# A graph network on one core: the index sort in portions between the steps of the dense first stage, and the row-table scatters in the second layer

### Which function is being tuned?

```python
deg_isqrt = max(segment_sum(ones, dst), 1) ** -0.5
# layer 0: maximum of the neighbours' rows over each source, one linear map of [H, H_neigh]
H_neigh = where(deg > 0, segment_max(H[dst], src), 0);  x += concat(H, H_neigh) @ W.T + b
# layer 1: edge network with two batch norms, summed into dst
h = relu(bn(concat(x[src], x[dst]) @ W1.T + b1));  x += segment_sum(relu(bn(h @ W2.T + b2)), dst)
# layer 2: messages with norms, leaky relu, rows scaled to length 1
msg = (h_src @ W1 + h_src * h_dst @ W2) * (norm[src] * norm[dst])
h = leaky(segment_sum(msg, dst) + h @ W1);  x += h / max(|h|, 1e-12)
# layer 3: weighted sum, two linear maps
x += relu(segment_sum(x[src] * coef, dst) @ W1 + b1) @ W2 + b2
```

### What was edited?

The barrier after the index stage is gone. The instructions of the index stage on DVE, SP and PE become generators; a step of the dense first stage runs one portion: up to eight compare steps or flips, a new portion at each turn of the layout. The turns use banks 2 and 3. After the sort, one portion of the tables' fields a step. Keys and the first ten x blocks are loaded ahead of the constants. The zeroing of the spare rows of `state` is dropped. The slots for the edge rows move from feature tiles into `hidden`. POOL gathers chunks 31 to 48 in sorted order as soon as all edge rows are stored and the sorted indices are there, the rest when the index is done. All 49 chunks of `map_ends` move into the second layer: of its 49 steps each issues one or two chunks of scatters or look-ups (65 in all, before 49); 33 chunks of look-ups are left behind the loop (before 15).

```diff
+        def sort_plan():
+            step, used, plan = -1, 0, []
+            for kind, _ in STEPS:
+                if kind == "turn" or used == 8:
+                    step, used = step + 1, 0
+                used += kind != "turn"
+                plan.append(step)
+            return plan
...
         def dense1_sync(sp):
...
+            index, kept = index_sync(sp), 4
+            edge_rows_sync(sp, 0, kept)
+            for b in range(12, BLOCKS + 12):
...
+                if b % 2:
+                    past = min(CHUNKS, kept + (2 if b // 2 - SYNC_LAG <= SORTED_AT else 1))
+                    edge_rows_sync(sp, kept, past)
+                    kept = past
+                if b % 2 and b // 2 - SYNC_LAG > SORTED_AT:
+                    next(index, None)
...
         def dense1_vector(v):
             nd = norm_d.begin("d1")
+            index = index_vector(v)
+            next(index)
...
-                              (3, lambda t: add(2 * t + 1)), (0, lambda t: nd.inverse(v, t)), (0, lambda t: nd.shift(v, t))])
+                              (3, lambda t: add(2 * t + 1)), (0, lambda t: next(index, None)),
+                              (0, lambda t: nd.inverse(v, t)), (0, lambda t: nd.shift(v, t))])
...
-            run_steps(PAIRS, [(2, lambda t: copy(2 * t)), (1, lambda t: relu(2 * t)), (0, lambda t: nd.root(a, t)),
+            run_steps(PAIRS, [(0, lambda t: sort_copy(a, t)), (2, lambda t: copy(2 * t)), (1, lambda t: relu(2 * t)),
+                              (0, lambda t: nd.root(a, t)),
...
-            run_steps(PAIRS, [(2, lambda t: product(2 * t)), (1, lambda t: turn(2 * t)), (2, lambda t: product(2 * t + 1)),
-                              (1, lambda t: turn(2 * t + 1))])
+            fields = index_tensor(p)
+
+            def index_turns(t):
+                sort_turn(p, t)
+                if t > SORTED_AT + 1:
+                    next(fields, None)
+
+            run_steps(PAIRS, [(0, index_turns), (2, lambda t: product(2 * t)), (1, lambda t: turn(2 * t)),
+                              (2, lambda t: product(2 * t + 1)), (1, lambda t: turn(2 * t + 1))])
...
-        def layer0_pool(pool, nmax, emax):
+        def layer0_pool(pool, emax):
 
             pool.wait_ge(pay_cleared, 1)
-            pool.wait_ge(map_in, 16 * (2 if N % P else 1))
-            for c in range(CHUNKS):
+            for s in range(8):
+                pool.wait_ge(e_kept[s], 16 * len(range(s, CHUNKS, 8)))
+            pool.wait_ge(fields_taken, 1)
+            for c in [*range(FREE, CHUNKS), *range(FREE)]:
+                if c == 0:
+                    pool.wait_ge(index_made, 1)
...
-            for c in range(EARLY_MAP):
-                map_ends(pool, nmax, c)
...
-        EARLY_MAP = 34
-        LATE_MAP = CHUNKS - EARLY_MAP
+        MAPS = 4 * CHUNKS // 3
...
             def map_step(c):
-                if c < LATE_MAP:
-                    map_ends(pool, nmax, EARLY_MAP + c)
-                else:
-                    find_rows(pool, nmax, c - LATE_MAP)
+                for i in range(MAPS * c // CHUNKS, MAPS * (c + 1) // CHUNKS):
+                    if i < CHUNKS:
+                        map_ends(pool, nmax, i)
+                    else:
+                        find_rows(pool, nmax, i - CHUNKS)
...
-            pool.wait_ge(engines_done, 4)
-            layer0_pool(pool, nmax, emax)
+            layer0_pool(pool, emax)
...
-            for c in range(CHUNKS - LATE_MAP, CHUNKS):
+            for c in range(MAPS - CHUNKS, CHUNKS):
                 find_rows(pool, nmax, c)
...
-            spare = state[N:N + TILES * P, :].rearrange("(c p g) d -> c p (g d)", p=P, g=G)
-            with sp.Fori(0, CHUNKS) as c:
-                sp.dma_start(spare[bass.ds(c, 1)].rearrange("o p f -> (o p) f"), zero_rows[:, :]).then_inc(spare_out, 16)
...
-            v.wait_ge(keys_in, 16 * (6 if LEFT else 3))
+            v.wait_ge(keys_in, 16 * (4 if LEFT else 2))
...
-            for kind, k in STEPS:
+            turns, at = 0, -1
+            for (kind, k), step in zip(STEPS, STEP_AT):
+                if step > at:
+                    yield
+                    if at < 0:
+                        bias_vector(v, link)
+                    at = step
```

More of the change, by code:

```diff
@@ L139, in build_gnn @@
         count_t = sb("count_t", [P, 2, 2 * P])
-        zero_rows = hidden[:, 19 * ROW + 2 * TILES * 4:][:, 0:G * XW]
+        zero_row = hidden[:, 19 * ROW + 2 * TILES * 4:][:, 0:P]
         relu_b = hidden[:, 19 * ROW + 2 * TILES * 4 + G * XW:][:, 0:P]
@@ L173, in build_gnn @@
         messages = [rows_ab[:, i] for i in range(4)]
-        e_slots = [feat_b4[:, i] for i in range(4)] + [feat_cd[:, i] for i in range(4)]
+        FREE = 31
+        assert late + 7 * ROW <= FREE * ROW and FREE + 8 < CHUNKS
+        e_slots = [hidden[:, (FREE + i) * ROW:(FREE + i + 1) * ROW] for i in range(8)]
         bn_parts = sb("bn_parts", [P, CHUNKS, 6])
@@ L180, in build_gnn @@
         bn_shift = sb("bn_shift", [P, 1])
-        PHASES = ["index", "layer0", "layer1a", "layer1b", "layer1c", "layer2", "layer3"]
+        PHASES = ["layer0", "layer1a", "layer1b", "layer1c", "layer2", "layer3"]
         engines_done = sem("engines_done")
@@ L353, in build_gnn @@
         mask_out, columns_out, table_ready = sem("mask_out"), sem("columns_out"), sem("table_ready")
+        index_made = sem("index_made")
         fields_ready, fields_turned, fields_taken = sem("fields_ready"), sem("fields_turned"), sem("fields_taken")
@@ L388, in build_gnn @@
         sort_spare = sort_a if SWAPS % 2 else sort_b
+        def sort_plan():
[6 more added lines that the diff above has]
+            return plan
+        STEP_AT = sort_plan()
+        SORTED_AT = STEP_AT[-1]
         dense_in, dense_out = sems("dense_in", 12), sems("dense_out", 4)
@@ L404, in build_gnn, with dense1_load @@
         hot_slots = [feat_a[:, 0], feat_a[:, 1], feat_cd[:, 2], feat_cd[:, 3]]
+        SYNC_LAG = 3
+        def dense1_load(sp, b):
+            n = parts_of(b)
+            sp.dma_start(x0_slots[b % 12][0:n], x_blocks[b * P:b * P + n, :]).then_inc(dense_in[b % 12], 16)
         def dense1_sync(sp):
[L407 to L412, removed]
-                if b < BLOCKS:
-                    n = parts_of(b)
-                    sp.dma_start(x0_slots[b % 12][0:n], x_blocks[b * P:b * P + n, :]).then_inc(dense_in[b % 12], 16)
+            index, kept = index_sync(sp), 4
+            edge_rows_sync(sp, 0, kept)
+            for b in range(12, BLOCKS + 12):
+                n = parts_of(b - 12)
+                wait(sp, d1_ready, b - 11)
+                sp.dma_start(state_blocks[(b - 12) * P:(b - 12) * P + n, :],
+                             rows_o[0:n, b % 4].rearrange("p g d -> p (g d)")).then_inc(dense_out[b % 4], 16)
+                if b < BLOCKS:
+                    dense1_load(sp, b)
+                if b % 2:
[4 more added lines that the diff above has]
+                    next(index, None)
+            sp.wait_ge(mask_out, 32)
+            sp.wait_ge(columns_out, 16)
             masks = mask_load(sp, 0, scanned0, mask_in0)
@@ L541, in edge_rows_sync @@
                 sp.dma_start(e_chunks[c], e_slots[s]).then_inc(e_kept[s], 16)
-        def layer0_pool(pool, nmax, emax):
+        def layer0_pool(pool, emax):
             pool.wait_ge(pay_cleared, 1)
-            pool.wait_ge(map_in, 16 * (2 if N % P else 1))
-            for c in range(CHUNKS):
+            for s in range(8):
[4 more added lines that the diff above has]
+                    pool.wait_ge(index_made, 1)
+                    pool.wait_ge(keys_out, 16 * 6)
+                    pool.wait_ge(columns_out, 16)
+                    pool.wait_ge(bias_in, 48)
                 for g in range(G):
@@ L681, in copy @@
                 nc.scalar.activation(messages[c % 4][:, :, 0:P], rows4(banks[3][:, :]), ACT.Copy).then_inc(l0_ready.sem, 1)
+            a.wait_ge(index_made, 1)
             run_steps(CHUNKS, [(0, lambda c: ne.root(a, c)), (1, relu), (3, copy)] + pick_scalar(a))
@@ L701, in product @@
                 last.then_inc(l0_mm.sem, 1)
+            p.wait_ge(index_made, 1)
             run_steps(CHUNKS, [(3, product), (2, turn)] + pick_tensor(p))
@@ L1376, in layer3_tensor, with index_sync @@
             run_steps(CHUNKS, [(4, second), (2, turn), (3, first)])
+        def index_sync(sp):
+            line_view = "(h q p) -> q h p"
+            sp.wait_ge(key_ready, 1)
+            for i in range(2):
+                sp.dma_start(key_line[i, 1:SORT + 1].rearrange(line_view, h=2, q=P),
+                             key_f[:, i, :].rearrange("q (h p) -> q h p", h=2)).then_inc(keys_out, 16)
+            sp.wait_ge(columns_ready, 1)
+            sp.dma_start(column_line[0, :].rearrange(line_view, h=2, q=P),
+                         sort_spare[:, 1, :].rearrange("q (h p) -> q h p", h=2)).then_inc(columns_out, 16)
+            sp.wait_ge(keys_out, 16 * 6)
+            for i in range(2):
```

(173 more changed lines are left out.)

3 lines of the change are left out of this document (removed).

### What does the profiler show before the change?

How to read it: one execution, slowest core, us unless ns; L and a number is a source line. 1 busy time by engine, 2 the same in 40 slices (tenths; PEclk the granted TensorE clock), 3 DMA queues, 4 the chain that set the end, 5 groups by cost and what they waited for, 6 DMA issues and landing times. The chain is left out here.

```text
span 3163.6 us, 42259 instructions
## 1 busy us (share of the span) xinstructions
PE 1831.1 (58%) x9549; PEld 1387.9 (44%) x9549; DVE 2308.6 (73%) x8951; ACT 1891.0 (60%) x5902; POOL 2094.2 (66%) x1971
## 2 busy tenths in 40 slices
PE   0111999996766355656665666574466664445443
PEld 0001666766666344444544454323356553222221
DVE  6642888886666389999999999858688885433332
ACT  0001999997666367777777777683377774222221
POOL 5767777776888876666666666730455544777777
PEclk9999999999898778888888778795688887555556
DMA  6344999985666477776666666418544442332322
GB/s 239 100 93 158 301 302 301 251 238 105 91 92 89 50 188 215 209 222 207 209 210 216 218 205 213 148 39 287 159 121 118 121 118 83 88 87 83 87 82 66
DMA packets 380358, 506.84 MB, mean 160 GB/s; under 512 B 66597, under 2 KB 195419, under 8 KB 380110
## 3 DMA queue, kind: packets, MB, share of 16 engines
q1 hardware_dynamic: 295438, 401.86, 40.8%
q0 software_dynamic: 84672, 102.29, 16.5%
HBM read 259.57 MB, written 245.95 MB: 160 GB/s over the span
## 5 line engine op out<-in xcount | busy, mean ns | idle before, releaser
L1135 POOL DMA_INDIRECT rows_ab<-state,src_row_t x392 | 393.5, 1004 | 411.5 <-SPq L1071 142.7
L866 PE MATMUL bank<-m1w,feat_a 128*128 128x128 f32 x1568 | 279.8, 337 | 158.7 <-DVE feat_b L775 103.7
L866 PEld LDWEIGHTS bank<-m1w,feat_a 128*128 128x128 f32 x1568 | 265.5, 250 | 224.0 <-issue 147.7
L711 POOL DMA_INDIRECT state<-rows_ab,end_t x196 | 304.4, 1553 | 72.0 <-issue 53.0
L893 POOL DMA_INDIRECT rows_o<-state,src_t x196 | 197.1, 1006 | 177.6 <-ACT nb_h L282 130.2
L243 DVE BATCH_NORM_STATS2 ne_stat<-rows_ab 128x6 f32<-128x128 f32 x392 | 85.2, 280 | 308.3 <-DMA rows_ab<-state,src_row_t 307.9
L282 ACT ACTIVATE na_h<-xin,nd_small 128x128 f32<-128x128 f32 x528 | 251.9, 767 | 0.5 <-DVE nd_small L275 0.5
L636 POOL DMA_INDIRECT src_row_t<-row_of,src_t x196 | 208.6, 1064 | 59.7 <-issue 59.7
L266 ACT ACTIVATE ne_small<-ne_small,eps_col 128x4 f32<-128x4 f32 (+1 forms) x147 | 43.4, 295 | 342.3 <-DVE ne_small L261 342.3
L903 POOL DMA_INDIRECT rows_o<-state,dst_t x196 | 204.2, 1042 | 59.7 <-issue 53.3
L627 POOL DMA_INDIRECT row_of<-end_rows,end_t x196 | 197.8, 1009 | 65.3 <-issue 65.3
(11 more groups left out here) (242 smaller groups left out, 6686.5 us busy)
## 6 DMA issues: line engine op xcount, KB each, us to landing
state<-rows_o SPq DMA_DIRECT2D x244, 260.0 KB, 3.9
state<-xin SPq DMA_DIRECT2D x195, 256.0 KB
out_x<-feat_cd SPq DMA_DIRECT2D x195, 256.0 KB
rows_ab<-state SPq DMA_DIRECT2D x131, 260.0 KB
xin<-in_x SPq DMA_DIRECT2D x131, 256.0 KB
mask<-mask_line SPq DMA_DIRECT2D x196, 128.0 KB, 3.4
xin<-state SPq DMA_DIRECT2D x98, 256.0 KB, 2.6
xin<-state SPq DMA_DIRECT2D x64, 260.0 KB
```

What stands on the lines that cost most here:

```text
L711: pool.indirect_dma_start(out=state, out_offset=index_of(end_t[:, 0, :], c, g), in_=messages[c % 4][:, g, :], in_offset=None, compute_op=A ...
L866: last = nc.tensor.matmul(banks[2 + b % 2][0:n, g * P:(g + 1) * P], feat_a[:, b % 2, g * P:g * P + n], W["m1w"][:, :], start=True, stop=True)
L1135: pool.indirect_dma_start(out=rows_ab[:, s, g, 0:width], out_offset=None, in_=source, in_offset=index_of(src_row_t[:, :], c, g), bounds_ch ...
```

### How fast was the old version?

| | before |
|---|---|
| median of 3 runs | 3171.41 us (3168.24 to 3171.53) |
| profiled execution | 3165.36 us, span 3163.6 us, granted clock 0.808 |
| busy PE / PEld / DVE / ACT / POOL | 1831.1 / 1387.9 / 2308.6 / 1891.0 / 2094.2 us |

### What happened to the run time?

Run time went down by 4.5%.

| | before | changed |
|---|---|---|
| median of 4 runs | 3170.11 us (3168.24 to 3171.53) | 3026.1 us (3023.83 to 3029.46) |
| ratio | | 0.9551, 95% interval 0.953 to 0.9572 |
| profiled execution | 3165.36 us | 3029.46 us |

What follows compares the result with a forecast made beforehand. ACT was taken to pace the dense first stage at 4.2 us a pair, DVE the roughly 20 pairs with sorting. 303 us removed, 35 + 116 + 15 = 166 added, 137 gained, 6 charged: 3040 us, range 2995 to 3090.

Steps and rivals of the forecast that it cites:

- the 303 us: Ahead of the dense first stage: nothing dense runs until the sort is over; 303 us counted as removed.
- start of the dense stage: First pair of blocks waits for constants and bias; with keys loaded first, 35 us were taken.
- pairs with the sort, beyond 4.2 us each: About 20 dense first-stage pairs carry the sort, DVE becomes the limit: 111 to 121 us more, 116 in the sum.
- pairs with table steps: Table steps after the sort fill DVE's slack of 0.6 us a pair and cost perhaps 15 us.
- net of the first stage: Index and dense first stage: 303 us removed, 166 added, 137 us gained.
- Hand-overs: DVE in the pairs with the sort: 15 to 25 us on top of 180 us of work.
- the strongest way to lose: In-order engines wait at each turn, sort pairs take 17 us, not 10; POOL costs 20: about 3190 us; slower 0.03.
- The moved scatters: Second layer: 64 more POOL issues, about 85 us, fit into 177.6 us idle; 6 us charged for late gathers.
- The room behind the last look-up: Second layer, POOL: 72 more look-ups, 94 us, fit into the gap from 2095.5 to 2239.2 us.
- the price of a look-up: POOL in the second layer: each of the 72 more look-ups takes 1.3 us.

### Why was the prediction right in its time and wrong in one reading?

The main cause of the measured outcome: the index stage, which had kept PE and ACT nearly idle until 302.8 us, now runs beside the dense first stage, and that stage ends at 578.2 us instead of 719.4. That is 141 us; the medians differ by 144.

**The time.** 3040 us had been forecast, with a range of 2995 to 3090; 3026.1 were measured. The sign and the place of the gain were right.

**The step that failed: what the index stage was waiting for.** The prediction said that nothing dense runs until the sort is over, and took the 303 us as the sort's. In the trace of the kernel before the last compare ends at 177.9 us and the last table at 232.0; the remaining 63.1 us DVE waits for SP, which stores gathered edge rows. With the row-table scatters moved to the second layer and the barrier freed of the edge rows, and the sort left whole in front, the kernel took 3107.0 us, 61 less than the 3167.7 of the kernel before in that series. So in this order some 61 us come from edge rows that no longer hold a barrier, and the 81 from there to 3026.1 are left for the sort and its tables beside the dense steps, with the earlier key loads and the dropped zeroing in them; these were not tried apart. Even the 232.0 us were not all the sort's: without the zeroing, which holds up the stores of edge rows, the tables ended 8.9 us earlier, since their first transfer stands behind 30 chunks of edge rows in SP's program. The forecast's sum came out near all the same, because the change takes both off the path. That part was luck: no step of the prediction said that the edge rows would stop holding the dense stage.

**The terms, by DVE's timeline.** The first dense statistics start at 29.6 us instead of 297.8. The first pair of blocks (pair 0) and the 19 behind it carry the sort, the next 13 the table steps; a pair without either takes 4.23 us.

| term | forecast, us | measured, us |
|---|---|---|
| start of the dense stage | 35 | 29.6 |
| pairs with the sort, beyond 4.2 us each | 116 | 104.7: 17.8 for pair 0 and 86.9 for 19 more |
| pairs with table steps | 15 | 19.7 |
| net of the first stage | -137 | -141.2 |

The extra of pair 0 is 22.0 - 4.2 us; 7.0 us of it wait for the constants, which are now loaded behind the first x blocks. The 19 pairs took 167.3 us, against 19 x 4.23 = 80.4; the 13 with table steps 74.7 against 55.0. The three terms come to 154.0 us where 166 had been forecast, mostly because the hand-overs were taken too large. Set against the 297.8 us, they leave 143.8; 1.7 us of the difference to 141.2 lie between 29.6 and 31.3 us, where pair 0's stretch was taken to begin.

**Hand-overs.** 15 to 25 us had been allowed for DVE waiting at the turns of the layout, and a chain of waits between the in-order engines was named as the strongest way to lose. In the pairs with the sort DVE waited 1.3 us for other engines and was busy 159.6 of 167.3 us; a pair took 8.8 us, not the feared 17. All that DVE stood still there is 7.7 us, against the 15 to 25. The turn of a portion (PE's transposes, ACT's copy) fits into the 3.6 us in which DVE does the statistics and adds of the pair: before, with no such work in front of it, DVE had waited 30.6 us for ACT at the 16 turns, 1.9 us each. The cost is DVE's own work: the compare passes, 101.3 us before and after, with flips 116.8, where 115 had been taken. The Trainium skill (VectorE: DVE Perf Modes, section "Mode 2×_2P — use both read ports for one tensor") says that an operation with one tensor source can read it through both ports, which one with two tensor sources can't; the trace agrees in so far as a maximum of two 128x256 halves takes 425 ns and a scalar operation on twice as many elements, 128x512, takes 427 ns.

**The moved scatters.** They had been said to fit into POOL's idle time, with 6 us charged. They fit, and cost nothing: the kernel before with only the scatters moved took 3167.4 us, beside 3167.7 (ratio 1.0, 0.9991 to 1.001). What the prediction did not say is that they were needed: with them put back into the first stage of the changed kernel it took 3145.5 us (one run), since the 136 issues hold POOL until 722.6 us and layer 0's scatters, which pace the next stretch, start 121.9 us later. A move that is worth nothing alone is worth 119 us once the stage in front of it is shorter.

**The room behind the last look-up.** 72 more look-ups had been put into the 143 us between POOL's last look-up and layer 2's first gather. Some 50 us had been expected to remain (143 less 94); 19.1 were left. The step that was mis-sized is the price of a look-up: it was taken at 1.3 us throughout, and the 123.6 us by which the gap shrank are 1.72 us for each of the 72 (last section).

**The dropped zeroing** was not priced. Left out of the kernel before alone, it brought the barrier 8.9 us forward and the median from 3167.7 to 3157.7 us; the interval of the ratio, 0.995 to 1.0007, reaches over 1, so by the times alone that gain is not certain. What it is worth inside the changed kernel was not measured.

### What carries over to other kernels?

A barrier has to be read from both sides: the end of the work that gives a stage its name, and the engine that the others wait for at the end; here the tables behind the sort were done 63 us before the barrier opened. Work of an engine that isn't the stage's limit can be spread between the steps of a longer stage. In this kernel it then cost about its busy time less that engine's slack, because each wait at a hand-over had other work of the same engine in front of it. When a stage is shortened, look for what another engine had been doing unnoticed under its length: that has to move too, or it becomes the new end.

### What did the runs show of the hardware?

POOL's time for one issue of an indirect DMA is not fixed. In the changed kernel the same look-up took 999 ns in one stretch and 1333 ns in another. The rows are the groups of POOL from 1872 to 1976 us and from 1984 to 2076 us, then the same instructions by stretch, whose last two columns are the DMA share and GB/s:

```profile
L678 POOL DMA_INDIRECT src_row_t<-row_of,src_t x80 | 79.9, 999 | 24.4 <-issue 24.4
...
L678 POOL DMA_INDIRECT src_row_t<-row_of,src_t x54 | 72.0, 1333 | 20.7 <-issue 20.7
...
1872.00:1976.00 104.00, 79.81 (x80) 0.89 0.13 43
1984.00:2076.00 92.00, 70.91 (x54) 0.50 0.89 290
```

So a gap that is to be filled with such issues should be priced by their length in that gap. The load of the DMA engines, 0.13 in the first stretch and 0.89 in the second, looks like the cause but is not enough. From 395 to 474 us the DMA share of the changed kernel is 0.93 and POOL's gathers take 999 ns. In the kernel before the gathers of edge rows took 1016 ns from 75 to 180 us, at a share of 0.32 with DVE at the sort, and 944 ns from 237 to 290 us, at 0.41 with DVE idle (groups of POOL in these three stretches):

```profile
L594 POOL DMA_INDIRECT hidden<-e_rows,idx_t x62 | 61.9, 999 | 18.9 <-issue 18.9
...
L533 POOL DMA_INDIRECT feat_b<-in_x,dst_e_t x46 | 46.8, 1016 | 14.0 <-issue 14.0
...
L533 POOL DMA_INDIRECT feat_b<-in_x,dst_e_t x19 | 17.9, 944 | 5.8 <-issue 5.8
```

A rival is what DVE runs at the time: in the stretch of the slow look-ups 42 scans of 1286 ns. By the timelines each of the 31 look-ups over 1.06 us overlaps one of them, but so do 20 of the 23 shorter ones. No run changed DVE's work or the DMA load alone, so the cause stays open.

In the pairs with the sort the granted clock of PE averaged 0.81 of full speed, between its two levels of 1.2 and 2.4 GHz, with PE busy 111.4 of 167.3 us; from 395 to 474 us, with PE busy 77.5 of 79.0 us, it was 1.00, the higher level. No wait for PE stands among DVE's waits in those pairs (1.3 us in all, for ACT), so the trace shows no time lost to the lower clock there.
